# One-unit weight loads in a pool of nine 8 KB slots, low halves written over the raw weights, and biases kept packed in SBUF

## The chip, the cores and the metric

The kernel runs on one core of a Trainium2 chip. The metric is the device time of one execution in microseconds (us); the kernel before takes 1002.14 us (median of three runs, 1002.11 to 1003.67). Engines are named as in the profile: PE is TensorE's matmul stream and PEld its weight loads, DVE is VectorE, ACT is ScalarE, POOL is GpSimd and SP is SyncE, which issues most of the DMAs. PE's clock is granted at one of two levels, 1.2 or 2.4 GHz; the profile gives it as a share, 0.50 or 1.00.

## The reference, cut to what matters

A graph attention layer over 96 nodes, a mixture of eight experts, a graph convolution and an 8-bit product follow each other, each added to x. Nearly all bytes are the experts' weights: 8 x (2 x 1024 x 2736 + 2736 x 1024) float32 numbers, 269 MB.

```python
x = x + gnn_attention(layernorm(x), src, dst, edge_type)
xs = layernorm(x)
w, sel = top_k(dist(xs, centroid), 2); we = scatter(softmax(w), sel)
for e in range(8):
    h = silu(xs @ Wg[e] + bg[e]) * (xs @ W1[e] + b1[e])
    out = out + we[:, e:e + 1] * (h @ W2[e] + b2[e])
x = x + out
x = x + gcn(layernorm(x), W, b)
rhs_scale = max(abs(rhs), axis=0) / 127
q_rhs = clip(round(rhs / rhs_scale), -127, 127)
x = x + (q_lhs @ q_rhs) * lhs_scale * rhs_scale
```

## The kernel before

**Split products.** Each float32 weight w is used as w_hi (w rounded to PE's format, an ACT cast) plus w_lo = w - w_hi (a DVE subtraction), and an activation likewise as x_hi and x_lo. A product is three matmuls: x_hi w_hi, x_lo w_hi, x_hi w_lo.

**Steps and units.** An expert's 2736 hidden columns are cut into three groups (`GROUPS`): 1024, 1024 and 688 columns wide. Step t = 3 e + g computes gate and up for one group and the down product of the group before. The code writes a step as (e, s) with t = 3 e + s and s = 1, 2, 3. A step has 12 units j: 0 to 3 gate, 4 to 7 up (two 128-row blocks of the matrix, all columns of the group; `wide`), 8 to 11 down (two 128-row chunks of W2, for the last group also single chunks; `down`). A full unit is 128 partitions x 2048 numbers, 8 KB per partition, 1 MB. In the profile a step begins with `add_biases`, four matmuls of line L1435. The steps with s = 2 have the narrow gate and up units (128x1376); the steps with s = 3 have the shorter down part.

**The path of a unit.** SP loads raw weights into `ring` (L480 wide, L490 and L493 down); ACT casts into `w_hi` (`split`, L723); DVE subtracts into `w_lo` (`split`, L1061); PE multiplies (L1450, L1464) and then increments s_unit. `ring` has eight slots of 16 KB per partition. Three hold raw weights (RAW = 3), and one load fills one slot with two units, so 6 raw units fit. `w_hi` and `w_lo` have four buffers each, in four further slots; ACT may not start unit u until PE has done unit u - 4 (`s_unit`). SP may load into a raw slot only when DVE has subtracted both units of the load before in it (`raw_free`, a wait on `s_lo`). Slot 5 holds x_hi, x_lo, h_hi, h_lo and h_row.

**Biases.** `load_bias` on POOL (L569) loads one expert's biases from HBM in 12 small DMAs into `bias_raw`, each twice into neighbouring rows; ACT (`bias_high`, L728) writes the high part into the even rows and DVE (`bias_low`, L1066) adds the low part in the odd ones, each one 128x1368 instruction per expert, at the end of step s = 2 of the expert before. `add_biases` waits for it (`s_bias`), then multiplies two rows by ones.

**The 8-bit right-hand side.** Beside the experts one block of 128 columns is quantised per expert: SP loads `rblk` (L514, after all 12 loads of step s = 1); DVE takes the maxima over 8 blocks (`rhs_maxima`, L1147, in s = 2 after unit 5), POOL reduces over partitions (L606), DVE makes the scales (`rhs_scales`, L1152 to L1156, in s = 2 after unit 9), and POOL does the other four steps, 128x1024 each: multiply (L611), clip (L614), round (L616), cast to bf16 (L618).

**Order on the engines.** In a step DVE does `split` 4, `h_low` (L1141), `split` 5 to 10, `gated` (L1122, which makes h_row), `split` 11, in s = 2 `bias_low`, and `split` 0 to 3 of the next step; ACT has the same order of units with `h_high` (L744) and `silu_step` (L735). After the last step the down product of the last group (`x_hi`, `x_lo` hold its h) is followed by the graph convolution (L1424, weights in `wt`) and the 8-bit product.

Of the kernel before, what the change touches and what calls it, by code (L numbers as in the profile page):

```python
# [6 lines left out]
def gnn_moe_gcn_int8_kernel(nc, x_in, src_in, dst_in, etype_in, etw_in,  # L7
# [31 lines left out]
    SLOTS, SLOT, RAW = 8, HC * D, 3  # L39
# [68 lines left out]
    with ctx:  # L108
# [15 lines left out]
        bias_raw = sb("bias_raw", [P, FF // 2])  # L124
        bias = sb("bias", [P, FF // 2], F32R)
        ones_r = sb("ones_r", [P, N], F32R)
        odd = sb("odd", [P, 2])
# [124 lines left out]
        s_full = [sem(f"s_full{s}") for s in range(SLOTS)]  # L252
# [71 lines left out]
        BIAS_LOADS = 16 * 4 * NG  # L324
        ROW_LOADS = 16 * (len(VECTORS) + 1)
# [85 lines left out]
        def unit_number(t, j):  # L411

# [34 lines left out]
        def _(sp):  # L447
# [1165 lines left out]
```

## Time and profile before

The profiled execution is another one than the timed three: it took 1004.76 us, of which 1002.9 us lie between the first and the last instruction.

| | before |
|---|---|
| median of 3 runs | 1002.14 us |
| profiled execution, of which span | 1004.76 us, 1002.9 us |
| mean granted PE clock | 0.963 |
| PE busy | 939.1 us, 94% |
| DVE busy | 828.2 us, 83% |
| ACT busy | 583.2 us, 58% |
| POOL busy | 263.6 us, 26% |
| HBM read | 307.98 MB, 307 GB/s over the span |
| expert steps (first to last bias matmul) | 165.7 to 919.3 us |
| granted PE clock from 165 to 198 us | 0.86 |
| cast of a full unit on ACT (L723, mean) | 1.91 us |
| bias cast on ACT (L728, mean) | 1.43 us |
| maxima on DVE (L1147, mean) | 2.04 us |
| scales on DVE, three instructions (L1152, L1155, L1156) | 0.22 + 0.95 + 0.16 us |
| one DMA issue on SP | 0.37 us |

Busy is the time in which an engine had at least one instruction of the program running. A busy PE is not a PE at its peak, since the ends of matmuls are modelled. The mean clock counts a stretch at 1.2 GHz as 0.50. "Waits" are idle times of an engine with what ended them. The DMA share is the mean busy share of the core's 16 DMA engines.

### The profile page before, as it was taken

Reading aid. Unit: us, or ns where it says so; the run is one execution under the profiler, and the core shown is the slowest. Engines: PE = TensorE matmul, PEld = TensorE weight load, DVE = VectorE, ACT = ScalarE, POOL = GpSimd, SP = SyncE. Lnnn points to the kernel's source line nnn. Section 1 sums busy time; section 2 is a strip of 40 time slices with the busy share of each in tenths; the row PEclk is TensorE's granted clock in tenths of the full one; section 3 lists DMA queues with packets and bytes.
Section 4 is the critical chain, followed back from the end, with each engine's and each line's share of the span. In section 5 each row is a group of like instructions: output and inputs, shape, how many; then the busy total and the mean of one; then the engine's idle time right before and its main releaser. Section 6 shows DMA issues by size and latency. Waiting matters only on the chain.

```text
span 1002.9 us, 12677 instructions
## 1 busy us (share of the span) xinstructions
PE 939.1 (94%) x4746; PEld 692.6 (69%) x4746; DVE 828.2 (83%) x615; ACT 583.2 (58%) x486; POOL 263.6 (26%) x211
## 2 busy tenths in 40 slices
PE   4899998999899999998999999999999998999885
PEld 4899754668567866685668666866677666667653
DVE  4765776878987998899788988998899879988964
ACT  1021264666657766776677757776677657666630
POOL 6720000200700075007000840192029204200510
PEclk9779998899899999998999999999999999999977
DMA  9999985778899998999999989989998989899600
GB/s 258 323 235 212 252 298 201 282 268 324 308 334 354 350 368 319 367 350 333 333 378 349 356 327 344 401 317 367 325 396 305 384 308 377 324 374 359 238 1 16
DMA packets 117529, 308.74 MB, mean 308 GB/s; under 512 B 7900, under 2 KB 44912, under 8 KB 117504
## 3 DMA queue, kind: packets, MB, share of 16 engines
q1 hardware_dynamic: 98656, 293.22, 81.3%
q10 hardware_dynamic: 15360, 14.68, 6.4%
q0 software_dynamic: 3488, 0.50, 0.4%
q8 instruction: 16, 0.26, 0.1%
q14 instruction: 9, 0.07, 0.0%
HBM read 307.98 MB, written 0.39 MB: 307 GB/s over the span
## 4 chain that ended last, share of the span: by engine, by line
PE 33%; DVE 25%; DMA 24%; issue 11%; ACT 6%; ACTq 1%; DVEq 0%; SPq 0%
DMA ring<-in_L_ffn_W_dram 21%; PE bank L1450 18%; DVE w_lo L1061 15%; PE bank L1464 5%; ACT w_hi L723 4%; PE bank L1288 4%; DVE h_row L1122 2%; PE bank L1295 1%; DMA ring<-in_L_gnn_wiv_dram 1%; DMA ring<-in_L_gnn_wk_dram 1%; DVE bias L1066 1%; DVE ring L981 1%; DVE h_lo L1141 1%; PE bank L1424 1%; DMA ring<-in_L_gnn_wq_dram 1%
## 5 line engine op out<-in xcount | busy, mean ns | idle before, releaser
L1061 DVE TENSOR_TENSOR w_lo<-ring,w_hi 128x2048 fp32r<-128x2048 f32 (+2 forms) x288 | 612.4, 2163 | 102.4 <-ACT w_hi L723 102.2
L723 ACT CAST w_hi<-ring 128x2048 fp32r<-128x2048 f32 (+2 forms) x288 | 489.9, 1737 | 252.1 <-DMA ring<-in_L_ffn_W_dram 115.0
L1450 PE MATMUL bank<-w_hi,x_hi 128*96 128x512 f32 (+1 forms) x768 | 196.5, 378 | 0.0
L1450 PE MATMUL bank<-w_lo,x_hi 128*96 128x512 f32 (+1 forms) x768 | 193.9, 375 | 2.2 <-DVE w_lo L1061 2.1
L1450 PE MATMUL bank<-w_hi,x_lo 128*96 128x512 f32 (+1 forms) x768 | 192.9, 373 | 0.0
L1450 PEld LDWEIGHTS bank<-w_lo,x_hi 128*96 128x96 f32 x768 | 123.3, 164 | 43.8 <-DVE w_lo L1061 8.7
L1450 PEld LDWEIGHTS bank<-w_hi,x_lo 128*96 128x96 f32 x768 | 124.6, 164 | 37.4
L1450 PEld LDWEIGHTS bank<-w_hi,x_hi 128*96 128x96 f32 x768 | 120.8, 164 | 38.8 <-issue 4.4
L606 POOL PARTITION_ALL_REDUCE arena<-arena x8 | 17.1, 2134 | 454.1 <-DVE arena L1147 454.1
L1464 PE MATMUL bank<-w_lo,h_hi 128*96 128x512 f32 (+1 forms) x340 | 95.4, 399 | 7.3 <-DVE w_lo L1061 6.7
L611 POOL TENSOR_TENSOR arena<-arena 128x1024 f32<-128x1024 f32 x8 | 76.3, 9543 | 79.4 <-issue 71.5
L1464 PE MATMUL bank<-w_hi,h_hi 128*96 128x512 f32 (+1 forms) x340 | 94.4, 396 | 0.4 <-ACT w_hi L723 0.4
L1464 PE MATMUL bank<-w_hi,h_lo 128*96 128x512 f32 (+1 forms) x340 | 93.6, 394 | 0.0
L1464 PEld LDWEIGHTS bank<-w_lo,h_hi 128*96 128x96 f32 (+1 forms) x340 | 52.8, 161 | 37.8 <-DVE w_lo L1061 17.5
L1464 PEld LDWEIGHTS bank<-w_hi,h_hi 128*96 128x96 f32 (+1 forms) x340 | 53.8, 161 | 25.7 <-issue 2.7
L1464 PEld LDWEIGHTS bank<-w_hi,h_lo 128*96 128x96 f32 (+1 forms) x340 | 54.8, 161 | 24.1
L569 POOL DMA_DIRECT2D bias_raw<-in_L_ffn_bg_dram x48 | 26.0, 547 | 141.0 <-PE bank L1525 139.1
L1288 PE MATMUL bank<-aT,wt 128*128 128x96 f32 x384 | 50.9, 301 | 4.8 <-DVE wt L981 4.2
L679 ACT ACTIVATE arena<-bank,cols 128x96 f32<-128x96 f32 x40 | 10.3, 341 | 75.9 <-PE bank L1288 75.8
L1288 PEld LDWEIGHTS bank<-aT,wt 128*128 128x128 f32 x384 | 50.0, 216 | 5.4 <-DVE wt L981 4.3
L981 DVE STREAM_TRANSPOSE wt<-ring 128x4096 f32<-128x4096 f32 x7 | 31.1, 4441 | 22.6 <-DMA ring<-in_L_gnn_wv_dram 9.7
L616 POOL TENSOR_SCALAR arena<-arena 128x1024 f32<-128x1024 f32 x8 | 42.5, 5316 | 0.7
(213 smaller groups left out, 682.4 us busy)
## 6 DMA issues: line engine op xcount, KB each, us to landing
ring<-in_L_ffn_W_dram SPq DMA_DIRECT2D x72, 2048.0 KB, 9.4
ring<-in_L_ffn_Wg_dram SPq DMA_DIRECT2D x32, 2048.0 KB, 8.8
ring<-in_L_ffn_Wg_dram SPq DMA_DIRECT2D x16, 1376.0 KB, 9.0
ring<-in_L_ffn_W_dram SPq DMA_DIRECT2D x16, 1376.0 KB, 6.8
ring<-in_L_gnn_wo_dram SPq DMA_DIRECT2D x2, 2048.0 KB, 14.4
arena<-in_L_ffn_rhs_dram SPq DMA_DIRECT2D x8, 512.0 KB, 10.8
ring<-in_L_ffn_W_dram SPq DMA_DIRECT2D x8, 512.0 KB, 4.3
ring<-in_L_gnn_wq_dram ACTq DMA_DIRECT2D x16, 128.0 KB, 7.4
```

The lines of the kernel that those rows point to most:

```text
L569: nc.gpsimd.dma_start(rows[:, c0 // 2:c0 // 2 + w], v[e, c0 + i % 2 * w:c0 + (i % 2 + 1) * w].partition_broadcast(2)).then_inc(s_braw, 16)
L606: nc.gpsimd.partition_all_reduce(rinv[:, 1, :], rmax, P, RMAX).then_inc(s_rall, 1)
L611: nc.gpsimd.tensor_tensor(rblk, rblk, rinv[:, 0:1, :].to_broadcast([P, KD, P]), ALU.mult).then_inc(s_rq, 1)
L616: nc.gpsimd.tensor_scalar(rblk, rblk, ROUND, ROUND, ALU.add, ALU.subtract).then_inc(s_rq, 1)
L679: last = nc.scalar.activation(dst[:, k, :], obank[hf][:, c * N:(c + 1) * N], ACT.Identity, bias=cols[:, m * KD + k:m * KD + k + 1])
L723: nc.scalar.copy(hi, raw).then_inc(s_hi, 1)
L981: nc.vector.transpose(dst, src).then_inc(s_wt, 1)
L1061: nc.vector.tensor_tensor(lo, raw, hi.bitcast(F32), ALU.subtract).then_inc(s_lo, 1)
L1122: last = nc.vector.scalar_tensor_tensor(row, up_banks[hb][0:N, 0:w], dist[:, 7, bass.ds(e + s // NG, 1)], row, ALU.mult, ALU.mult)
L1288: last = nc.tensor.matmul(b[:, c * N:(c + 1) * N], w[:, k, col:col + P], src[:, k, :], start=(k == 0), stop=(k == KD - 1))
L1450: last = nc.tensor.matmul((gate_banks, up_banks)[kind][hb][0:N, 0:w], xp[:, k, :], part[:, i, hb * w:(hb + 1) * w], start=False, stop=(par ...
L1464: last = nc.tensor.matmul(acc_bank[hf][0:N, :], hp[rows, at, :], part[rows, i, hf * HALF:(hf + 1) * HALF], start=False, stop=(end and part ...
```

## The change

- **Loads of one unit.** RAW goes from 3 slots of two units to 9 slots of one unit (8 KB per partition) in ring slots 0 to 4. Each unit has its own DMA (1 MB instead of 2 MB) with its own semaphore (`s_raw`). ACT waits for each unit's DMA.
- **Low halves over the raw weights.** `w_lo[r]` is the raw slot r itself: DVE writes raw - w_hi in place. A raw slot is therefore free when PE has used the unit, and SP's wait goes from `s_lo` to `s_unit`: unit u is loaded after PE has done unit u - 9. `w_hi` keeps four buffers. `gcn_lo` is written over `wt`.
- **Start.** Units 0 to 7 are loaded as ring slots 0 to 3 come free; unit 8 after the wo products (`s_o`). ACT and DVE split four units instead of three before the layer norm.
- **Packed biases.** All experts' biases are loaded once (12 DMAs), split by two ACT copies and two DVE subtractions into `bias_hi` and `bias_lo` (96 rows), and each step's four two-row pieces are copied from SBUF to SBUF by POOL's DMAs (`spread_bias`, four per step) three steps ahead, into `bias` with one semaphore per group. `bias_high`, `bias_low` and `odd` go. `add_biases` waits on `s_bias[g]`.
- **The right-hand side.** The `rblk` load goes ahead of unit 8 of step s = 1; the maxima move to s = 1 after unit 9, the scales to s = 2 after unit 5. The multiply goes from POOL to DVE (in `rhs_scales`), round and cast from POOL to ACT (`rhs_round`, two activations in s = 2 after unit 9); the clip stays on POOL.
- **gcn_b** goes to row 0 of `h_row` after the last transposes of h (`s_tr`).

```diff
-    SLOTS, SLOT, RAW = 8, HC * D, 3
+    SLOTS, SLOT, RAW = 8, HC * D, 9
...
-        for u, slot in enumerate((EARLY_SLOT, EARLY_SLOT + 1, HSLOTS - 1, WT2_SLOT)):
-            ex_at[0] = slot * SLOT * 4
+        ex_at[0] = EARLY_SLOT * SLOT * 4
+        for u in range(UNITS):
             w_hi.append(expert_buffer(f"w_hi{u}", [UNIT], F32R))
-            w_lo.append(expert_buffer(f"w_lo{u}", [UNIT], F32R))
+        ex_at[0] = 0
+        for r in range(RAW):
+            w_lo.append(expert_buffer(f"w_lo{r}", [UNIT], F32R))
+        gcn_lo = nc.alloc_sbuf_tensor_at("gcn_lo", [P, KD, D], F32R, offset=ring_at + SLOTS * SLOT * 4)
...
+        def raw_slot(e, s, j):
+            t = NG * e + s
+            return (unit_number(t, j) if isinstance(t, int) else first_unit(s) + j) % RAW
+        def raw_loaded(e, s, j):
+            t = NG * e + s
             if isinstance(t, int):
-                return load_number(t, i) % RAW
-            return (1 + i) % RAW
-        def raw_loads(e, s, i):
-            t = NG * e + s
-            slot = raw_slot(t, i)
-            if isinstance(t, int):
-                n = load_number(t, i)
-                count = n // RAW + 1
-                if slot == 0 and n >= RAW:
-                    count += (n - 3) // 18
-                if t > LAST_STEP and i == 5:
-                    count += 1
-            else:
-                count = 6 * e + (6 * s - 2 + i) // RAW + 1
-                if slot == 0:
-                    count = count + e + (6 * s - 5 + i) // 18
-            return 16 * (count + RAW_HALVES[slot])
+                return 16 * (unit_number(t, j) // RAW + 1)
+            return 16 * (12 * NG // RAW * e + (first_unit(s) + j) // RAW + 1)
...
+            def load_next(e, s, j):
+                t = NG * e + s
+                sp.wait_ge(s_unit, unit_number(t, j) - RAW + 1)
+                load_unit(e, s, j)
...
+                for j in range(1, 12):
+                    if s == 1 and j == 8:
+                        sp.wait_ge(s_rq, 4 * e + 1)
+                        sp.dma_start(rblk, rhs_blocks[e]).then_inc(s_rblk, 16)
+                    load_next(e, s, j)
+                if not isinstance(e, int) or NG * e + s < LAST_STEP:
+                    load_next(e, s + 1, 0)
+            for j in range(8):
+                if j % 2 == 0:
+                    half_freed(LAST[j // 2])
+                load_unit(0, 0, j)
+            sp.wait_ge(s_o, 2 * LO + 2)
+            load_unit(0, 1, 0)
...
+            def spread_bias(t):
+                e, g = t // NG, t % NG
+                w = group_width(g) // 2
+                if t >= NG:
+                    pool.wait_ge(s_open, t - NG + 1)
+                for r, part in enumerate((bias_hi, bias_lo)):
+                    for hb in range(2):
+                        row = bias_row(e, g, 0, hb)
+                        nc.gpsimd.dma_start(bias[B * hb + r:B * hb + r + 2 * B + 1:2 * B, g, 0:w],
+                                            part[row:row + NE + 1:NE, 0:w]).then_inc(s_bias[g], 16)
...
+            def rhs_clip(e):
                 pool.wait_ge(s_rq, 4 * e + 2)
                 nc.gpsimd.tensor_scalar(rblk, rblk, INT8_MAX, -INT8_MAX, ALU.min, ALU.max).then_inc(s_rq, 1)
-                pool.wait_ge(s_rq, 4 * e + 3)
-                nc.gpsimd.tensor_scalar(rblk, rblk, ROUND, ROUND, ALU.add, ALU.subtract).then_inc(s_rq, 1)
-                pool.wait_ge(s_rq, 4 * e + 4)
-                nc.gpsimd.tensor_copy(blk_q, rblk).then_inc(s_rq, 1)
-                pool.wait_ge(s_rq, 4 * e + 5)
+            pool.wait_ge(s_blo, 1)
+            spread_bias(0)
+            spread_bias(1)
+            spread_bias(2)
             early_tenants_gone(pool)
             pool.sem_inc(s_rq, 1)
-            for e in range(NE):
-                pool.wait_ge(s_bias, e + 1)
-                if e < NE - 1:
-                    load_bias(e + 1)
-                else:
-                    nc.gpsimd.dma_start(bias_raw[0:1, 0:D], gcn_b.partition_broadcast(1)).then_inc(s_gcnb, 16)
-                rhs_reduce(e)
-                rhs_round(e)
+            for t in range(NG, LAST_STEP + 1):
+                spread_bias(t)
+                if t % NG == 1:
+                    rhs_reduce(t // NG - 1)
+                if t % NG == 2:
+                    rhs_clip(t // NG - 1)
+            rhs_reduce(NE - 1)
+            rhs_clip(NE - 1)
+            pool.wait_ge(s_tr, LAST_STEP + 1)
+            nc.gpsimd.dma_start(h_row[0:1, :], gcn_b.partition_broadcast(1)).then_inc(s_gcnb, 16)
...
+                act.wait_ge(s_raw[raw_slot(e, s, j)], raw_loaded(e, s, j))
                 u = unit_number(t, j)
                 if not isinstance(u, int) or u >= UNITS:
                     act.wait_ge(s_unit, u - UNITS + 1)
-                raw, hi, _ = unit_views(t, j, g)
+                raw, hi, _ = unit_views(e, s, j)
                 nc.scalar.copy(hi, raw).then_inc(s_hi, 1)
-            def bias_high(e):
-                act.wait_ge(s_braw, BIAS_LOADS * (e + 1))
-                nc.scalar.activation(bias[:, :], bias_raw[:, :], ACT.Copy, scale=odd[:, 1:2]).then_inc(s_bhi, 1)
+            def rhs_round(e):
+                act.wait_ge(s_rq, 4 * e + 3)
+                nc.scalar.activation(rblk, rblk, ACT.Copy, bias=ROUND).then_inc(s_rq, 1)
+                act.wait_ge(s_rq, 4 * e + 4)
+                nc.scalar.activation(rhs_q.rearrange("p k (b n) -> p b k n", n=P)[:, e, :, :], rblk, ACT.Copy,
+                                     bias=-ROUND).then_inc(s_rq, 1)
...
-                if s == 2 and more:
-                    act.wait_ge(s_open, t + 1)
-                    bias_high(e + 1)
                 for j in range(8, 12):
                     split(e, s, j)
+                    if s == 2 and j == 9:
+                        rhs_round(e)
...
+            dve.wait_ge(s_bhi, 2)
+            for hi, lo in zip(bias_parts(bias_hi), bias_parts(bias_lo)):
+                last = nc.vector.tensor_tensor(lo, lo.bitcast(F32), hi.bitcast(F32), ALU.subtract)
+            last.then_inc(s_blo, 1)
...
+                dve.wait_ge(s_rinv, e + 1)
+                nc.vector.tensor_tensor(rblk, rblk, rinv[:, 0:1, :].to_broadcast([P, KD, P]), ALU.mult).then_inc(s_rq, 1)
...
+                    if s == 1 and j == 9:
+                        rhs_maxima(e)
                     if s == 2 and j == 5:
-                        rhs_maxima(e)
-                    if s == 2 and j == 9:
                         rhs_scales(e)
                 gated(e, s)
                 split(e, s, 11)
-                if s == 2 and (not isinstance(t, int) or t < LAST_STEP):
-                    bias_low(e + 1)
...
-                pe.wait_ge(s_bias, e + s // NG + 1)
-                first = GROUPS[s % NG][0] * P // 2
+                pe.wait_ge(s_bias[s % NG], 64 * (e + s // NG) + 64)
                 for i in range(4):
                     rows = slice(B * i, B * i + 2)
-                    last = nc.tensor.matmul(tbank[i][0:N, 0:w], ones_r[rows, :], bias[rows, first:first + w],
+                    last = nc.tensor.matmul(tbank[i][0:N, 0:w], ones_r[rows, :], bias[rows, s % NG, 0:w],
```

## Rows read from the trace of the kernel before

**Rows 1.** Windows: length, busy PE PEld DVE ACT POOL (count), clock, DMA share, GB/s.

```profile
233.62:919.34 685.72, 670.72 (x3180) 483.95 (x3180) 607.87 (x372) 468.02 (x343) 200.75 (x108) 0.99 0.94 348
...
627.00:660.00 33.00, 32.47 (x179) 26.17 (x178) 30.73 (x23) 23.78 (x18) 11.62 (x2) 1.00 1.01 393
```

**Rows 2.** SP waits, whole span: total us, times, longest us.

```profile
SPq L480 <- DVE w_lo L1061: 452.4, 93, 16.3
```

**Rows 3.** ACT's waits from 166 to 958 us.

```profile
ACT w_hi L723 <- DMA ring<-in_L_ffn_W_dram: 115.0, 71, 3.9
...
ACT w_hi L723 <- PE bank L1450: 40.7, 30, 7.6
```

**Rows 4.** PEld's waits from 166 to 958 us.

```profile
PEld bank L1464 <- DVE w_lo L1061: 17.5, 26, 1.9
...
PEld bank L1435 <- DVE bias L1066: 8.2, 7, 1.6
```

**Rows 5.** Timeline of PE, starts of four steps: start us, us, instruction.

```profile
496.57 0.48 PE L1435 MATMUL bank<-bias,ones_r 2*96 2x512 f32 x4
...
531.16 0.40 PE L1435 MATMUL bank<-bias,ones_r 2*96 2x344 f32 x4
...
558.80 0.47 PE L1435 MATMUL bank<-bias,ones_r 2*96 2x512 f32 x4 [0.34 <-DVE bias L1066]
...
590.62 0.48 PE L1435 MATMUL bank<-bias,ones_r 2*96 2x512 f32 x4
```

**Rows 6.** DMA issues from 233 to 919 us: KB each, median us to landing.

```profile
ring<-in_L_ffn_W_dram SPq DMA_DIRECT2D x63, 2048.0 KB, 9.6
...
ring<-in_L_ffn_W_dram SPq DMA_DIRECT2D x7, 512.0 KB, 4.2
...
bias_raw<-in_L_ffn_bg_dram POOLq DMA_DIRECT2D x24, 4.0 KB, 4.9
```

**Rows 7.** Groups by shape: count, busy us, mean ns of one, idle before.

```profile
L1061 DVE TENSOR_TENSOR w_lo<-ring,w_hi 128x2048 fp32r<-128x2048 f32 x208 | 493.3, 2407 | 87.3 <-ACT w_hi L723 87.1
...
L1061 DVE TENSOR_TENSOR w_lo<-ring,w_hi 128x1024 fp32r<-128x1024 f32 x16 | 19.4, 1219 | 0.0
...
L723 ACT CAST w_hi<-ring 128x1024 fp32r<-128x1024 f32 x16 | 16.5, 1049 | 3.5 <-PE bank L1450 2.9 <-PE bank L1464 0.4
...
L1066 DVE SCALAR_TENSOR_TENSOR bias<-bias_raw,odd,bias 128x1368 fp32r<-128x1368 f32 x8 | 15.4, 1925 | 0.0
```

**Rows 8.** Timeline of PE where an expert ends, and the window behind it.

```profile
459.33 1.19 PE L1464 MATMUL bank<-w_lo,h_hi 128*96 128x512 f32 x4 [1.43 <-DVE w_lo L1061]
461.66 0.74 PE L1435 MATMUL bank<-bias,ones_r 2*96 2x512 f32 x4 [1.15 <-DVE bias L1066]
...
461.60:468.40 6.80, 6.74 (x22) 4.45 (x23) 6.80 (x4) 3.02 (x3) 6.44 (x3) 0.50 0.79 287
```

**Rows 9.** Timeline of DVE at the same place.

```profile
452.56 2.28 DVE L1061 TENSOR_TENSOR w_lo<-ring,w_hi 128x2048 fp32r<-128x2048 f32 x1
...
455.73 3.54 DVE L1061 TENSOR_TENSOR w_lo<-ring,w_hi 128x2048 fp32r<-128x2048 f32 x1
459.19 2.41 DVE L1066 SCALAR_TENSOR_TENSOR bias<-bias_raw,odd,bias 128x1368 fp32r<-128x1368 f32 x1
```

**Rows 10.** Timeline of POOL at the same place, and 100 us earlier.

```profile
457.22 2.95 POOL L614 TENSOR_SCALAR arena<-arena 128x1024 f32<-128x1024 f32 x1
460.25 4.87 POOL L616 TENSOR_SCALAR arena<-arena 128x1024 f32<-128x1024 f32 x1
...
358.20 14.87 POOL L611 TENSOR_TENSOR arena<-arena 128x1024 f32<-128x1024 f32 x1 [10.31 <-issue]
```

**Rows 11.** Timeline of PE at the start of the experts.

```profile
165.67 0.74 PE L1435 MATMUL bank<-bias,ones_r 2*96 2x512 f32 x4
```

**Rows 12.** Timeline of PE after the last step; chain piece just before.

```profile
952.55 1.53 PE L1464 MATMUL bank<-w_hi,x_hi 128*96 128x512 f32 x4 [3.87 <-DVE x_lo L1141]
...
944.79 6.98 DVE w_lo L1061 x2
```

More of the change, by code:

```diff
@@ L324, in gnn_moe_gcn_int8_kernel, with bias_row, bias_parts @@
         BIAS_LOADS = 16 * 4 * NG
+        def bias_row(e, g, kind, hb):
+            return (2 * g + hb) * 2 * NE + kind * NE + e
+        def bias_parts(v):
+            whole = 4 * 2 * NE
+            return v[0:whole, :], v[whole:12 * NE, 0:group_width(NG - 1) // 2]
         ROW_LOADS = 16 * (len(VECTORS) + 1)
@@ L476, in _ @@
                         sp.dma_start(dst, src).then_inc(s_full[s], 16)
-            def load_wide(e, g, a, slot, src):
-                c0, w = GROUPS[g][0] * P, group_width(g)
-                sp.dma_start(ring[:, slot, 0:HC * w].rearrange("p (k w) -> p k w", w=w),
-                             src[e, a * HALF:(a + 1) * HALF, c0:c0 + w].rearrange("(k p) w -> p k w", p=P)
-                             ).then_inc(s_full[slot], 16)
-            def load_down(e, g, b, slot):
-                first, last = down_chunks(g, 2 * b)[0], down_chunks(g, 2 * b + 1)[-1]
-                w = sum(CW[c] for c in range(first, last + 1))
-                whole, row = w // P, e * FF + first * P
-                rows = W2.rearrange("e f d -> (e f) d")
-                dst = ring[:, slot, :].rearrange("p (c d) -> p c d", d=D)
-                sp.dma_start(dst[:, 0:whole, :], rows[bass.ds(row, whole * P), :].rearrange("(c p) d -> p c d", p=P)
-                             ).then_inc(s_full[slot], 16)
-                if w % P:
-                    sp.dma_start(dst[0:w % P, whole, :], rows[bass.ds(row + whole * P, w % P), :]).then_inc(s_full[slot], 16)
@@ L517, in _, with load_unit @@
-            half_freed(LAST[0])
-            load_wide(0, 0, 0, 0, Wg)
-            half_freed(LAST[1])
-            load_wide(0, 0, 1, 1, Wg)
-            half_freed(LAST[2])
-            load_wide(0, 0, 0, 2, W1)
-            raw_free(3)
-            load_wide(0, 0, 1, 0, W1)
+            def load_unit(e, s, j):
+                t, kind = NG * e + s, j // 4
+                g = s - 1 if kind == DOWN else s % NG
+                raw, r = unit_views(e, s, j)[0], raw_slot(e, s, j)
+                if kind == DOWN:
+                    chunks_ = down_chunks(g, j - 8)
+                    w = sum(CW[c] for c in chunks_)
+                    part = W2.rearrange("e f d -> (e f) d")[bass.ds(e * FF + chunks_[0] * P, w), :]
+                    if w < P:
+                        raw, src = raw[:, 0, :], part
+                    else:
+                        src = part.rearrange("(c p) d -> p c d", p=P)
+                else:
+                    c0, w = GROUPS[g][0] * P, group_width(g)
+                    k0 = 2 * (j % 4) * P
+                    src = (Wg, W1)[kind][s // NG:NE][e, k0:k0 + 2 * P, c0:c0 + w].rearrange("(k p) w -> p k w", p=P)
+                sp.dma_start(raw, src).then_inc(s_raw[r], 16)
@@ L1084, in _ @@
             nc.vector.tensor_copy(aT[:, 0:HC, :], chunks(obank[0][:, 0:HC * N])).then_inc(s_aT0, 1)
[L1085 removed]
+            for j in range(4, 7):
                 split(0, 0, j)
@@ L1453, in wide, with down @@
                 last.then_inc(s_unit, 1)
-            def down(t, j, g, h, end=False):
-                _, hi, lo = unit_views(t, j, g)
+            def down(e, s, j, h, end=False):
+                t, g = NG * e + s, s - 1
+                _, hi, lo = unit_views(e, s, j)
                 for hp, part, ready in ((h[0], hi, s_hi), (h[1], hi, s_hi), (h[0], lo, s_lo)):
@@ L1538, in _ @@
             for j in range(8, 12):
-                down(t, j, NG - 1, (x_hi, x_lo), end=True)
+                down(NE - 1, NG, j, (x_hi, x_lo), end=True)
             pe.wait_ge(s_gcnb, 16)
```

146 lines of the change are left out of this document (48 added, 98 removed).

## The prediction

> **What bounds the kernel now.** I read the page's busy table first (PE 94%), and then asked where PE does not run at its own pace, since a busy PE need not be at its pace. The stretch of 21 steps from 233.62 to 919.34 us is seven experts long: 685.7 us, or 98.0 us per expert [rows 1]. Undisturbed steps of each kind stand in the starts of four successive steps [rows 5]: 34.59 us for the full step s = 1 (496.57 to 531.16), 27.64 us for s = 2 (531.16 to 558.80), 31.82 us for s = 3 (558.80 to 590.62). That is 94.05 us per expert and 658.4 us for seven, so 27.3 us of the stretch are not PE's own pace. These are what a change of buffers can win there.
>
> Who takes them is seen from the waits. PE's weight loads wait for DVE: 17.5 us for w_lo in the down product alone, and 8.2 us for the biases, which is 7 waits, one per expert [rows 4]. The place where an expert ends shows both in a row, 1.43 and 1.15 us, and then a window of 6.8 us in which PE's clock is granted at 0.50, that is 1.2 GHz [rows 8]. Half a clock over 6.8 us costs up to 3.4 us of PE work. At the experts' ends that cost no such window the price is the wait alone.
>
> Why DVE is late is not its load: 607.9 us busy of 685.7 [rows 1]. It waits for ACT, and ACT waits for weights: 115.0 us for one tensor's loads against 40.7 us for PE's buffers [rows 3]. Yet the DMAs are at a share of 0.94, and one window holds 1.01 with 393 GB/s [rows 1], so they are close to full but not full. SP waits 452.4 us for DVE's subtraction before it may load again [rows 2]. So there is a ring: a load lands after 9.6 us [rows 6], one cast (1.9 us; this and other short durations without a row stand in the table of the profile) and two subtractions of 2.28 us [rows 9] free its slot, 16.1 us in all. Three slots carry six units, which PE uses up in 6 x 34.59 / 12 = 17.3 us. Only 1.2 us of slack is in the ring, and whatever DVE does besides in that time (maxima 2.0, biases 1.9, waits for POOL) comes out of PE's time.
>
> **The ring after.** A slot is one unit and is held until PE is done: cast 1.9, subtraction 2.3, PE 2.9, together 7.1 us. Nine units last 25.9 us at PE's pace. That leaves 18.8 us for the landing, against 9.6 us measured for twice the size [rows 6]. When DVE is just ahead of PE, seven units can be on their way instead of five. When DVE is three units ahead, about five are, as before. So the gain is not a deeper ring at rest but one that refills after a disturbance. The number of DMA instructions doubles; at 0.37 us of SP for one per 2.9 us that is hidden. rblk is still loaded ahead of or behind the same number of bytes; its wait on `s_rq` (the block before, done over 20 units earlier) holds nobody. Only for the first block does the unit queued behind it wait, some 2 us with eight units of cover.
>
> **DVE.** Removed per expert: the bias instruction, 1.9 us [rows 7]. Added: the multiply, 128x1024, two operands in SBUF; nearest row 1.22 us [rows 7]. Contention: the full subtraction takes 2.28 us undisturbed [rows 9] and 2.41 in the mean of 208 [rows 7], so 0.125 x 26 = 3.3 us per expert are lost beside POOL, as in the subtraction of 3.54 us [rows 9] beside multiply and clip [rows 10]. Multiply, round and cast leave POOL, the clip stays; I let 1.0 us of 3.3 stand. Sum: -1.9 + 1.2 - 2.3 = -3.0 us on 86.8 us per expert. Most of what goes stood where the waits of [rows 8] are. What comes is put early in s = 2: scales 1.3, multiply 1.2 and a disturbance by the clip, 3.9 us together, and the units there are narrow (PE gains 0.3 us on each). If DVE isn't three units ahead at that place, PE waits up to 3 us. I price that at 0.7 us per expert, 5 us in all, between 0 and 2 us per expert.
>
> **ACT.** Minus 1.4 us (bias), plus two 128x1024 instructions at 1.05 us [rows 7]: +0.7 us per expert on an engine that is busy 468 of 686 us [rows 1]. `rhs_round` makes ACT wait for the clip, and the casts of units 10 on are queued behind it. The clip comes 2.6 us after DVE's unit 5 and takes 2.95 us beside DVE [rows 10]; ACT reaches the place only after PE has done unit 5 and the cast of unit 9. The cover is four units of PE, over 9 us; price 0.
>
> **Biases.** `spread_bias` lands three steps ahead; the 8.2 us of waits go whole, and with them the cause of the low clock in [rows 8]. What is late next there is w_lo, whose subtraction no longer stands behind POOL's multiply. The one place without cover is the first: PE needs the biases at 165.67 us [rows 11]. The four casts and subtractions and then the bias parts end on DVE near 158.4 us by the durations above, POOL issues until 160.8, and a small DMA lands after 4.9 us [rows 6]: 165.0 to 165.7. Between 0 and 2 us; I take 0.
>
> **After the last step** PE waits 3.87 us for x_lo, behind two subtractions that took 6.98 us [rows 12] instead of 4.5, since POOL's last block ran beside them; that block's multiply, round and cast are gone from POOL and its clip is done earlier, and the loads came earlier. The wait goes, and the low clock behind it, worth 1.5 us: I take 4.5 of 5.4 us. The rest of the tail and the start are unchanged.
>
> **The DMAs as the next bound.** 0.94 x 685.7 = 645 us at full share, against 658 us of PE: 98%. So PE stays the bound, barely.
>
> The Trainium skill ("DMA: Bandwidth & Descriptors", section "Bandwidth") speaks against this: it asks for at least 1 MiB per DMA and gives 78% of the peak at 1 MB, with a fixed part of 2.0 us; an estimate by its fit is 4.4 us for one unit alone against 6.8 us for two. By this case's rows the sum stays, as several transfers are under way at once; were they one at a time, the sum would be the slower rival below.
>
> The Trainium skill ("SBUF — State Buffer", section "SBUF: two separate sides") has VectorE instructions with two SBUF inputs and GpSimd instructions that read SBUF exclude one another for the whole instruction. The trace agrees (3.54 us for 2.28 beside POOL), and by it the multiply moved to VectorE removes a partner; the sum is the same.
>
> **Sum.** Steps: 27.3 - 5 = 22.3 us. Tail: 4.5 us. Together 26.8 us. The profiled execution of 1004.8 us (1002.9 of it span) becomes 978; it is 2.6 us above the median of the runs, so the median goes from 1002.1 to 975.
>
> **Rivals.**
> 1. *DVE stays late.* The inserts in s = 2 find DVE without a lead, PE waits 1.5 to 2 us per expert there, and a low clock follows now and then. For it: 86.8 us per expert on DVE is much, and after the change it is still 84 of 94. The gain is then half, 12 us: 990.
> 2. *The DMAs bind.* The full-share rate is 348 / 0.94 = 370 GB/s. If one-unit transfers bring it to 357, the steps take 239 MB / 357 = 669 us, a gain of 17 us and with the tail 21: 981.
> 3. *Slower: transfers of half the size move fewer bytes.* Place: the 16 DMA engines, in every step. It decides where the rate at full share falls under 348 GB/s. At 340 the steps take 702 us, +16 us; less the tail: 1014. For it: a 512 KB load lands after 4.2 us, a 2048 KB one after 9.6 [rows 6], so small ones are dearer per byte. Against: those times hold the queue of others, and the packets (rows of 4 KB) are the same.
> 4. *Slower: a starved clip.* POOL's multiply once took 14.87 us while DVE's subtractions followed each other without a pause [rows 10]. A clip as late as that would hold ACT some 12 us too long and PE some 7 us per expert: about 1030. Against: instructions with one input took 2.95 and 4.87 us there.
> 5. *It does not do what it says:* the 6% of free DMA share is not usable, and PE's waits keep their sum. Only the tail moves, and a late first bias takes some of it: 1001.
>
> **How the numbers follow.** Forecast 975 (968 to 981 with its own bounds): 0.60. Rival 1: 0.14. Rival 2: 0.11. Rival 3: 0.06. Rival 4: 0.03. Rival 5: 0.06. Lower end: all of 27.3, 5.4 and up to 5 us of low clock near the start (0.86 over the first 33 us in the table), 964. Upper end: beyond rival 1, 993; about 0.15 lie above. A measurement tells about 0.2% (2 us) from no change. Faster takes the forecast, rivals 1 and 2 and a part of 5: 0.87; same 0.04; slower 0.09.
>
> **What would show it.** PE's waits for w_lo and for the biases near 0 from step 2 on; every s = 3 step at 31.8; the mean subtraction near 2.32 us; SP waiting for PE instead of DVE; ACT waiting more for PE than for DMAs; a share of 0.97 or more. Wrong would be: DMA share at 1.0 with less than 365 GB/s (rival 2 or 3), a wait of ACT in front of the round of over 9 us (rival 4), waits for w_lo in s = 2 behind the multiply (rival 1), PE idle before the bias matmuls at 165 us.

## The result, and the profile after

The changed kernel takes 967.91 us (median of 4 runs, 965.50 to 969.89) against 1002.90 us (1002.11 to 1003.67, 4 runs) for the kernel before. The ratio is 0.966 with a 95% interval of [0.963, 0.969]. The profiled execution took 969.9 us, 968.2 of them span.

| | before | after |
|---|---|---|
| span of the profiled execution | 1002.9 us | 968.2 us |
| start of the steps (first bias matmul) | 165.67 | 167.74 |
| start of step 2 | 233.62 | 233.62 |
| start of step 23, the last | 919.34 | 889.60 |
| steps 2 to 22, seven experts | 685.72 us | 655.98 us |
| from the start of step 23 to the end | 83.6 us | 78.6 us |

So the 34.7 us are 29.7 in the steps and 5.0 behind them. Nothing came or went before 233.62 us, in sum: this execution reached the experts 2.1 us later (the profiled executions of all kernels here do so between 163.9 and 169.0 us), and its steps 0 and 1 were 2.1 us shorter. A second stretch of low clock, 3.4 instead of 6.8 us long, is worth up to 1.7 of these. That the two are equal is chance.

The same stretch as in [rows 1] in the changed kernel (window, length, busy PE, PEld, DVE, ACT and POOL with counts, clock, DMA share, GB/s):

```profile
233.62:889.60 655.98, 655.98 (x3179) 483.92 (x3178) 590.06 (x372) 478.13 (x350) 76.11 (x90) 1.00 0.98 365
```

PE is busy for all of it. DVE fell from 607.9 to 590.1 us, POOL from 200.8 to 76.1, and the same bytes in less time are 365 instead of 348 GB/s.

The starts of four successive steps, to be read beside [rows 5]:

```profile
480.28 0.48 PE L1416 MATMUL bank<-bias,ones_r 2*96 2x512 f32 x4
...
514.88 0.40 PE L1416 MATMUL bank<-bias,ones_r 2*96 2x344 f32 x4
...
542.13 0.47 PE L1416 MATMUL bank<-bias,ones_r 2*96 2x512 f32 x4
...
573.96 0.48 PE L1416 MATMUL bank<-bias,ones_r 2*96 2x512 f32 x4
```

They are 34.60 us (s = 1), 27.25 (s = 2) and 31.83 (s = 3), and all others of their kind from step 2 on agree within 0.25 us. Seven experts of 93.68 us are 655.8 us: nothing but PE's own pace is left.

Where the waits went. ACT's, from 166 to 930 us (beside [rows 3]):

```profile
ACT w_hi L712 <- PE bank L1431: 132.1, 143, 6.6
ACT w_hi L712 <- PE bank L1446: 73.5, 62, 1.7
```

SP's over the whole span (beside [rows 2]):

```profile
SPq L487 <- PE bank L1431: 382.0, 190, 10.2
SPq L487 <- PE bank L1446: 177.2, 88, 2.4
```

PE's weight loads' own longest waits (beside [rows 4]):

```profile
PEld bank L1416 <- issue: 11.2, 24, 2.5
...
PEld bank L1431 <- issue: 5.0, 23, 0.2
```

ACT no longer waits for any load, only for PE to free a w_hi buffer. SP waits for PE too. PE's waits for w_lo and for the biases are not in the list any more; "issue" is what the bias matmuls and one weight load cost in a step. The profile's chain of work that ended last says the same. After:

```profile
PE 86%; DVE 6%; DMA 3%; ACT 2%; issue 1%; ACTq 1%; SPq 0%; DVEq 0%
PE bank L1431 47%; PE bank L1446 24%; PE bank L1270 5%; PE bank L1277 3%; DVE w_lo L1046 3%; DMA ring<-in_L_gnn_wiv_dram 1%; PE bank L1455 1%; DMA ring<-in_L_gnn_wk_dram 1%; PE bank L1416 1%; PE bank L1406 1%; PE bank L1563 1%; DMA ring<-in_L_gnn_wq_dram 1%; ACTq L649 1%; PE bank L1310 1%; DVE ring L971 0%
```

Before, the same part of the page, which the prediction does not use:

```profile
PE 33%; DVE 25%; DMA 24%; issue 11%; ACT 6%; ACTq 1%; DVEq 0%; SPq 0%
DMA ring<-in_L_ffn_W_dram 21%; PE bank L1450 18%; DVE w_lo L1061 15%; PE bank L1464 5%; ACT w_hi L723 4%; PE bank L1288 4%; DVE h_row L1122 2%; PE bank L1295 1%; DMA ring<-in_L_gnn_wiv_dram 1%; DMA ring<-in_L_gnn_wk_dram 1%; DVE bias L1066 1%; DVE ring L981 1%; DVE h_lo L1141 1%; PE bank L1424 1%; DMA ring<-in_L_gnn_wq_dram 1%
```

### The profile page after: what moved, and what is told of

Its sections match the earlier page's. It is cut to its first block, busy times and chain, and to the rows that moved or that the text cites. A ratio compares the mean times of both kernels' runs of the same rounds, so it can differ in the third digit from the quotient of the medians.

```text
span 968.2 us, 13055 instructions
## 1 busy us (share of the span) xinstructions
PE 922.4 (95%) x4746; PEld 691.1 (71%) x4746; DVE 808.0 (83%) x615; ACT 594.6 (61%) x496; POOL 131.0 (14%) x198
## 4 chain that ended last, share of the span: by engine, by line
PE 86%; DVE 6%; DMA 3%; ACT 2%; issue 1%; ACTq 1%; SPq 0%; DVEq 0%
PE bank L1431 47%; PE bank L1446 24%; PE bank L1270 5%; PE bank L1277 3%; DVE w_lo L1046 3%; DMA ring<-in_L_gnn_wiv_dram 1%; PE bank L1455 1%; DMA ring<-in_L_gnn_wk_dram 1%; PE bank L1416 1%; PE bank L1406 1%; PE bank L1563 1%; DMA ring<-in_L_gnn_wq_dram 1%; ACTq L649 1%; PE bank L1310 1%; DVE ring L971 0%
## 5 line engine op out<-in xcount | busy, mean ns | idle before, releaser
L1046 DVE TENSOR_TENSOR w_lo<-ring,w_hi 128x2048 fp32r<-128x2048 f32 (+3 forms) x288 | 593.9, 2094 | 85.8 <-ACT w_hi L712 85.4
L712 ACT CAST w_hi<-ring 128x2048 fp32r<-128x2048 f32 (+3 forms) x288 | 495.6, 1739 | 205.6 <-PE bank L1431 132.1
L1431 PE MATMUL bank<-w_hi,x_hi 128*96 128x512 f32 (+1 forms) x768 | 194.1, 375 | 0.0
L1431 PE MATMUL bank<-w_hi,x_lo 128*96 128x512 f32 (+1 forms) x768 | 190.9, 370 | 0.0
L1431 PE MATMUL bank<-w_lo,x_hi 128*96 128x512 f32 (+1 forms) x768 | 190.4, 370 | 0.0
L1446 PE MATMUL bank<-w_hi,h_lo 128*96 128x512 f32 (+1 forms) x340 | 93.7, 394 | 0.0
L567 POOL DMA_DIRECT2D bias<-bias_hi x48 | 29.0, 609 | 445.6 <-PE bank L1416 317.5
L1446 PEld LDWEIGHTS bank<-w_hi,h_lo 128*96 128x96 f32 (+1 forms) x340 | 54.7, 161 | 24.1
L601 POOL PARTITION_ALL_REDUCE arena<-arena x8 | 21.2, 2648 | 220.0 <-DVE arena L1129 220.0
L971 DVE STREAM_TRANSPOSE wt<-ring 128x4096 f32<-128x4096 f32 x7 | 31.1, 4442 | 17.2 <-DMA ring<-in_L_gnn_wv_dram 8.0
L971 DVE STREAM_TRANSPOSE ring<-ring 128x4096 f32<-128x4096 f32 x6 | 26.7, 4443 | 18.8 <-PE bank L1270 5.5
L1104 DVE SCALAR_TENSOR_TENSOR h_row<-bank,dist,h_row 96x512 f32<-96x512 f32 (+1 forms) x48 | 30.8, 680 | 2.6 <-PE bank L1431 2.6
```

Of the source, the lines that this page charges most:

```text
L567: nc.gpsimd.dma_start(bias[B * hb + r:B * hb + r + 2 * B + 1:2 * B, g, 0:w], part[row:row + NE + 1:NE, 0:w]).then_inc(s_bias[g], 16)
L601: nc.gpsimd.partition_all_reduce(rinv[:, 1, :], rmax, P, RMAX).then_inc(s_rall, 1)
L712: nc.scalar.copy(hi, raw).then_inc(s_hi, 1)
L971: nc.vector.transpose(dst, src).then_inc(s_wt, 1)
L1046: nc.vector.tensor_tensor(lo, raw, hi.bitcast(F32), ALU.subtract).then_inc(s_lo, 1)
L1104: last = nc.vector.scalar_tensor_tensor(row, up_banks[hb][0:N, 0:w], dist[:, 7, bass.ds(e + s // NG, 1)], row, ALU.mult, ALU.mult)
```

## The experiments

"Steps 2 to 22" is always the stretch from the start of step 2 to that of step 23, and a ratio is against the kernel before as it ran beside it.

### Which half of the change: bias_rhs and ring_only

bias_rhs is the kernel before with the packed biases and the moved 8-bit steps. The loads stay as they were (the rblk load goes ahead of the down loads, so that it is there in time):

```diff
+            spread_bias(0)
+            spread_bias(1)
+            spread_bias(2)
...
-                if s == 2 and (not isinstance(t, int) or t < LAST_STEP):
-                    bias_low(e + 1)
...
+                    if s == 2 and j == 9:
+                        rhs_round(e)
```

> The kernel before with the packed biases and the moved steps of the 8-bit side alone; its three two-unit slots, freed by DVE's subtraction, stay. Theory R (the gain comes from a ring of loads that has slack): the waits for the biases go (8 us and some low clock) and the wait for x_lo after the last step (4 us), but DVE still paces the loads, so steps of 27 to 31 us remain where s = 2 and the time is 983 to 992 us. Theory D (the gain comes from taking work and POOL's interference off DVE): most of it comes here, 968 to 976 us.

995.9 us, ratio 0.993 [0.990, 0.996]. Its steps 2 to 22, and PEld's waits:

```profile
234.40:912.65 678.25, 664.73 (x3179) 480.19 (x3179) 581.29 (x370) 470.69 (x350) 75.99 (x90) 1.00 0.94 351
```

```profile
PEld bank L1473 <- DVE w_lo L1074: 20.4, 31, 1.0
PEld bank L1459 <- DVE w_lo L1074: 11.1, 15, 1.4
```

Before, the wide units' own line was

```profile
PEld bank L1450 <- DVE w_lo L1061: 8.7, 21, 1.0
```

678.3 us instead of 685.7: the waits for the biases are gone, but those for w_lo rose, from 17.5 us in [rows 4] to 20.4 in the down product and from 8.7 to 11.1 in the wide units. DVE has 26.6 us less to do than before and is still the one waited for. Theory D falls. The time is even above what theory R gave.

ring_only is the changed kernel with everything of the biases and the 8-bit side as before:

```diff
-            for t in range(NG, LAST_STEP + 1):
-                spread_bias(t)
+            for e in range(NE):
+                pool.wait_ge(s_bias, e + 1)
+                if e < NE - 1:
+                    load_bias(e + 1)
...
+                rhs_reduce(e)
+                rhs_round(e)
```

> The changed kernel with the biases and the 8-bit side as before: only the nine one-unit slots, freed by PE, with the low halves in place. Theory R: seven experts take 656 to 662 us as in the changed kernel, with waits for the biases where an expert ends at most 1 us each; 968 to 976 us. Theory D: DVE is late at each expert's end as before, 8 us of waits for the biases and the low clock behind them stay, 985 to 995 us.

969.6 us, ratio 0.966 [0.962, 0.970], the changed kernel's own. Its steps, its mean full subtraction and POOL's multiply:

```profile
233.31:891.18 657.87, 656.12 (x3179) 483.49 (x3178) 600.57 (x372) 474.17 (x343) 292.42 (x108) 1.00 0.98 364
```

```profile
L1034 DVE TENSOR_TENSOR w_lo<-ring,w_hi 128x2048 fp32r<-128x2048 f32 x208 | 477.8, 2333 | 50.6 <-ACT w_hi L699 50.1
...
L590 POOL TENSOR_TENSOR arena<-arena 128x1024 f32<-128x1024 f32 x8 | 190.7, 23843 | 87.7 <-issue 87.7
```

657.9 us, 1.9 us above the changed kernel, nearly all of it where the first of the seven experts begins (a step s = 2 of 28.74 us and a step s = 3 of 32.59). POOL has all its four 8-bit steps and the bias instruction of DVE stands where it stood, and yet PE keeps its pace. So work taken off DVE was worth about 2 us here, and 7 us in the old ring, each read from one execution.

POOL is busy 292 us, more than before with the same work, since its multiply takes 23.8 us in the mean (9.5 before). The subtractions take 2.33 us, 0.02 more than in the changed kernel: where the two engines meet, POOL pays nearly all of it here.

### Which part of the ring: units_apart and depth6

units_apart takes one thing over from the new ring, the size of a load. Raw weights have six one-unit slots (the same 48 KB per partition as before), freed by DVE; w_lo has its own buffers; biases and 8-bit side are as before.

```diff
-    SLOTS, SLOT, RAW = 8, HC * D, 3
+    SLOTS, SLOT, RAW = 8, HC * D, 6
...
-                sp.wait_ge(s_lo, 2 * n - 2 * RAW + 2)
+                sp.wait_ge(s_lo, unit_number(t, j) - RAW + 1)
+                load_unit(e, s, j)
```

> The kernel before with loads of one unit alone: six one-unit slots, each freed by DVE's subtraction of that unit, low halves in their own four buffers, biases and 8-bit side as before. Ring sum: landing 6 to 9 us, cast 1.9, subtraction 2.3, so 10 to 13 us against 17.3 us of PE for six units, 4 us or more of slack instead of 1.2. Theory R1 (size of a load decides the slack): 978 to 988 us. Theory R2 (only the number of slots, or who frees them, counts): 998 to 1003 us. Rival 3 of the prediction (smaller loads are dearer): 1005 us or more.

971.8 us, ratio 0.968 [0.965, 0.971]: better than any theory gave it. Its steps, and SP's waits:

```profile
234.56:892.37 657.81, 656.08 (x3180) 483.45 (x3180) 602.15 (x372) 474.41 (x343) 292.73 (x108) 1.00 0.98 364
```

```profile
SPq L476 <- DVE w_lo L1034: 588.9, 281, 14.7
```

The steps take 657.8 us. SP still waits for DVE all the time, as in [rows 2], and PE is at its pace. With the same memory for raw weights, the same releaser and the same work on every engine, loads of one unit brought 27.9 of the 29.7 us.

depth6 is the changed kernel with six slots instead of nine:

```diff
-    SLOTS, SLOT, RAW = 8, HC * D, 9
+    SLOTS, SLOT, RAW = 8, HC * D, 6
```

> The changed kernel with six slots instead of nine. Six units are 17.3 us of PE, less 7.1 us for cast, subtraction and PE, leaves 10.2 us for a landing that took 8.1 us with nine slots. If nine are needed for the slack: waits for w_lo come back, 975 to 990 us. If the size of a load and the unloaded DVE suffice: within 3 us of the changed kernel, 966 to 971 us.

983.0 us, ratio 0.980 [0.977, 0.983]:

```profile
232.60:897.71 665.11, 661.15 (x3180) 481.83 (x3179) 587.80 (x371) 482.13 (x350) 76.39 (x90) 1.00 0.97 360
```

```profile
ACT w_hi L715 <- DMA ring<-in_L_ffn_W_dram: 100.1, 110, 2.4
ACT w_hi L715 <- PE bank L1434: 46.2, 44, 7.6
```

665.1 us, and ACT waits 100 us for loads again. Low halves over the raw weights hold a slot until PE is done: six such slots are 7 us worse in the steps than six that DVE frees, though DVE has less to do in depth6. Seven or eight of them were not run. Nine of them (72 KB per partition) do the work of six and of four buffers for w_lo (80 KB).

### What about the pairs: pair_free, pair_land, pair_both

All three are units_apart, with one DMA and one semaphore per unit. pair_free asks for two units together when both slots are free; pair_land casts the first of a pair when both have landed; pair_both does both.

```diff
# pair_free
-                sp.wait_ge(s_lo, unit_number(t, j) - RAW + 1)
+                if j % 2 == 0:
+                    sp.wait_ge(s_lo, unit_number(t, j) - RAW + 2)
# pair_land
                 act.wait_ge(s_raw[raw_slot(e, s, j)], raw_loaded(e, s, j))
+                if j % 2 == 0:
+                    act.wait_ge(s_raw[raw_slot(e, s, j + 1)], raw_loaded(e, s, j + 1))
```

> units_apart (six one-unit slots freed by DVE, 971.8 us), with one thing put back: two units are asked for together, when DVE has subtracted both units that lay there before. Each still has its own DMA and its own semaphore. Theory L (what hurt was that two units had to land before the first could be cast): stays at 970 to 976 us. Theory F (what hurt was that a slot is freed by its second subtraction, 2.2 us after the first): 985 to 1003 us.

> units_apart with the other thing put back: SP asks for each unit as soon as its slot is free, but ACT casts the first unit of a pair only when both have landed. Theory L: 985 to 1003 us. Theory F: 970 to 976 us. If each alone costs little and only both together fill the ring, both kernels stay under 980 us.

pair_free: 976.9 us, 0.975 [0.968, 0.981]. pair_land: 974.0 us, 0.973 [0.966, 0.980]. Their steps in this order:

```profile
234.06:896.51 662.45, 657.20 (x3179) 483.15 (x3179) 613.22 (x372) 476.75 (x343) 239.02 (x108) 1.00 0.97 361
```

```profile
234.07:891.92 657.85, 656.13 (x3179) 483.51 (x3178) 613.70 (x372) 470.50 (x343) 247.26 (x108) 1.00 0.97 363
```

662.5 and 657.9 us. Neither L nor F, but the third case of the expectation: each half of the pairing alone costs little, 4.6 us or nothing in the steps.

> units_apart with both things put back: units are asked for in pairs when both slots are free (pair_free, 976.9 us), and the first unit of a pair is cast only when both have landed (pair_land, 974.0 us). What is left of the step from the kernel before is that a pair comes by two 1 MB DMAs, one behind the other, instead of one of 2 MB. Theory P (the pairing is the cause, in both its halves): 998 to 1004 us, as the kernel before. Theory M (one 2 MB DMA is itself slower to land or holds less in flight): 978 to 990 us.

1003.9 us, 1.002 [0.999, 1.006]. No gain is left in the time:

```profile
237.53:919.27 681.74, 665.13 (x3179) 482.74 (x3178) 606.73 (x372) 468.71 (x343) 169.35 (x108) 0.99 0.94 350
```

```profile
PEld bank L1441 <- DVE w_lo L1037: 15.0, 18, 1.9
PEld bank L1411 <- DVE bias L1042: 9.2, 7, 1.6
```

681.7 us, and the waits are like those of [rows 4], 15.0 us for w_lo in the down product and 9.2 us for the biases. So the pairing is worth 23.9 of the 27.9 us that units_apart brought in the steps. The other 4.0 us are not settled by a run; low clock, 6.8 us of it here and 13.7 us before, makes up to 3.4 of them. A unit lands as fast as in units_apart. First units_apart, then pair_both, KB and median us to landing:

```profile
ring<-in_L_ffn_W_dram SPq DMA_DIRECT2D x126, 1024.0 KB, 7.5
```

```profile
ring<-in_L_ffn_W_dram SPq DMA_DIRECT2D x122, 1024.0 KB, 7.6
```

So it isn't that a DMA of 2 MB is slow. It is the two waits on a pair, in sum. This can be read from the traces: the n-th load, cast and subtraction belong together, and a slot's next load is the sixth unit (or the third pair) after it. Means over steps 2 to 22, in us, rounded one by one:

| | landing | until the cast | cast | until the subtraction | subtraction | until the next load | in all |
|---|---|---|---|---|---|---|---|
| before (pairs) | 8.9 | 0.2 | 1.7 | 0.8 | 4.6 (two) | 0.1 | 16.3 |
| units_apart | 7.2 | 3.2 | 1.7 | 1.3 | 2.1 | 0.1 | 15.7 |
| pair_both | 7.3 | 2.3 | 1.7 | 1.1 | 2.2 | 1.6 | 16.2 |

PE at its own pace uses up six units in 655.98 / 42 = 15.6 us on average. In units_apart a landed unit lies for 3.2 us until ACT may cast it: that is the room in the ring. In pair_both the 2.3 us are none: the first unit of a pair waits 2.6 us, mostly for the second to land, the second 2.1 us, mostly for the first one's cast. And the first unit's slot waits 2.6 us more, for the second one's subtraction. Either wait alone nearly fits into the room, both together make a ring slower than PE. In the kernel before a pair was cast 0.2 us after it landed, so the ring had no room at all.

### The pace of the rings alone: light_before, light_apart, light_after, light_half

These leave out the products x_lo w_hi and h_lo w_hi in all units, so PE has a third less to do there:

```diff
-                for xp, part, ready in ((x_hi, hi, s_hi), (x_lo, hi, s_hi), (x_hi, lo, s_lo)):
+                for xp, part, ready in ((x_hi, hi, s_hi), (x_hi, lo, s_lo)):
...
-                for hp, part, ready in ((h[0], hi, s_hi), (h[1], hi, s_hi), (h[0], lo, s_lo)):
+                for hp, part, ready in ((h[0], hi, s_hi), (h[0], lo, s_lo)):
```

> The kernel before without the x_lo w_hi (and h_lo w_hi) products, so that PE does two thirds of its work per unit and cannot be the bound. It shows the pace of the old ring by itself. Ring sum of the prediction: 16.1 us for six full units, so some 90 us per expert and 940 to 970 us in all, with DMAs at a share well under 1. If PE was what held the kernel before (ring with plenty of room): under 900 us.

992.2 us, 0.991 [0.988, 0.995]. Its steps, and ACT's waits:

```profile
222.26:907.60 685.34, 540.35 (x2201) 339.20 (x2200) 606.05 (x372) 465.41 (x343) 211.60 (x108) 0.92 0.94 349
```

```profile
ACT w_hi L723 <- DMA ring<-in_L_ffn_W_dram: 119.6, 71, 4.4
ACT w_hi L723 <- DMA ring<-in_L_ffn_Wg_dram: 85.5, 40, 5.7
```

685.3 us, against 685.7 with the full work [rows 1], where 940 to 970 us in all had been expected from the prediction's sum. A third of PE's work taken away changes nothing, and the mean way round a slot is the same 16.3 us, part by part within 0.1. The old kernel's steps were not PE's pace with disturbances; in sum they were the ring's pace. (Step by step they differ: those with s = 3 take 30.4 to 31.1 us here and 31.8 or more before, those with s = 1 36.3 to 37.9 here and 34.6 to 37.4 before.) PE's clock was low for 109 us of these steps, but ACT waited only 14 us for PE against 205 for loads, so PE's clock hardly held the ring.

> units_apart without the x_lo w_hi and h_lo w_hi products: the pace of six one-unit slots by itself, beside 992 us for three two-unit slots (light_before) and 905 us for the new ring (light_after). DVE still has the biases and POOL's interference, 87 to 90 us per expert. If one-unit slots give the ring room enough: 920 to 945 us, DVE over 95% busy. If six slots with a cast and a subtraction bind: 950 to 975 us, ACT waiting for DMAs.

928.5 us, 0.928 [0.919, 0.936], from two runs:

```profile
223.44:850.93 627.49, 520.68 (x2199) 336.27 (x2198) 607.28 (x372) 473.80 (x342) 202.46 (x108) 0.93 0.99 380
```

627.5 us, DVE busy 607.3 of them (97%). Six one-unit slots let DVE run nearly without a pause.

> The changed kernel without the same products: the pace of the new ring by itself. If the DMAs are the next bound, as the share of 0.98 in the changed kernel says: 92 us per expert against 93.7, 950 to 960 us, share 0.99 or more at about 370 GB/s, ACT waiting for DMAs. If the share overstates how full they are: DVE becomes the bound at 84 to 87 us per expert, 895 to 920 us.

904.8 us, 0.903 [0.891, 0.915], two runs (898.2 and 911.3):

```profile
222.05:820.58 598.53, 509.28 (x2201) 335.29 (x2200) 580.47 (x372) 475.86 (x350) 88.90 (x90) 0.95 1.03 398
```

```profile
ring<-in_L_ffn_W_dram SPq DMA_DIRECT2D x127, 1024.0 KB, 12.0
```

598.5 us: DVE is busy 580.5 (97%) and the DMAs move 398 GB/s, with landings of 12.0 us. On average 4.5 MB are under way, against 2.5 MB in the changed kernel.

light_half is light_after with two DMAs of 512 KB for each unit:

```diff
-                sp.dma_start(raw, src).then_inc(s_raw[r], 16)
+                for k in range(2):
+                    sp.dma_start(raw[:, k:k + 1, :], src[:, k:k + 1, :]).then_inc(s_raw[r], 16)
```

The two units of an expert that hold a single chunk of rows are cut by columns instead, into rows of 2 KB.

> light_after with each unit loaded by two DMAs of half a unit (512 KB) into the same slot; ACT waits for both. It measures rival 3 of the prediction, that smaller transfers move fewer bytes, where the DMAs run at 399 GB/s. If size costs rate: under 380 GB/s over the steps and 925 us or more. If not: 390 to 400 GB/s and 896 to 912 us.

901.7 us, 0.901 [0.895, 0.907]:

```profile
222.31:820.70 598.39, 508.94 (x2199) 334.38 (x2198) 580.43 (x372) 476.65 (x350) 78.12 (x90) 0.95 1.03 397
```

```profile
ring<-in_L_ffn_W_dram SPq DMA_DIRECT2D x253, 512.0 KB, 10.8
```

397 GB/s in pieces of 512 KB against 398 in pieces of 1 MB, with 4.0 MB under way. DVE is 97% busy in both and sets the pace, so this shows that the smaller pieces cost nothing up to 398 GB/s, not what they would reach without DVE.

## Why the prediction was right, and where it was not

The forecast of 975 us was 7 us too slow; the measured 967.9 lies at the lower edge of the forecast's own 968 to 981, and in the range. By its steps:

- **PE's own pace** as the place where the gain ends: right. 94.05 us per expert were read from [rows 5], 655.98 / 7 = 93.71 are measured. The s = 2 step of 27.64 us still had a short wait in it; the free one is 27.25. Over seven experts PE's pace is 658.4 - 656.0 = 2.4 us better than read.
- **The residual** of 5 us for DVE's inserts in s = 2: it is 0. That term, the 2.4 us of the one before and 0.5 us in the tail (5.0 against 4.5) make the 7.9 us by which the sum was too small (34.7 against 26.8).
- **What bounds the kernel:** the step that failed as a reading, though not in its number. I took the ring to have 1.2 us of slack and PE to be the bound with disturbances by DVE. The way round of 16.1 us was about right: 16.3 are measured, 16.8 for the slots filled in s = 1. What I held against it was wrong: 17.3 us are six units of a full step s = 1, while an expert's 36 units take PE 93.7 us, 15.6 us for six. So the ring was slower than PE by 0.7 us for every six units, and light_before shows that it needs 97.9 us per expert with a third of PE's work gone as well. The number came out all the same because I had taken the whole difference between the measured 98.0 us and PE's 94.05 as what can be won, and that does not depend on who takes it. The chain of the page, with 24% of DMA and 25% of DVE against 33% of PE, pointed there.
- **Which part earns it:** I wrote that the gain was a ring that refills, because slots are freed later but there are more of them. The ring does refill, but by the size of a load (units_apart). Nine slots only pay for what writing in place costs (depth6). I had let "seven units can be on their way instead of five" stand for what refills it, and given the size of a load hardly a part. On average 2.5 MB were under way in the changed kernel's steps, and 3.0 MB before: fewer, not more.
- **DVE:** -3.0 us per expert forecast, (607.9 - 590.1) / 7 = 2.5 measured. The subtraction was to fall to 2.32 us and fell to 2.31; the multiply was to take 1.22 us and took 1.23; two ACT instructions 1.05 each and took 1.06; the clip 2.95 us or more and took 1.98:

```profile
L1046 DVE TENSOR_TENSOR w_lo<-ring,w_hi 128x2048 fp32r<-128x2048 f32 x208 | 475.3, 2314 | 66.3 <-ACT w_hi L712 66.1
...
L605 POOL TENSOR_SCALAR arena<-arena 128x1024 f32<-128x1024 f32 x8 | 15.8, 1975 | 83.2 <-issue 65.0 <-DVE arena L1140 18.2
...
L1140 DVE TENSOR_TENSOR arena<-arena 128x1024 f32<-128x1024 f32 x8 | 9.8, 1225 | 0.0
...
L717 ACT ACTIVATE arena<-arena 128x1024 f32<-128x1024 f32 x8 | 8.5, 1062 | 0.0
```

  The terms are right in size and worth 2 us by ring_only. The reason given for the faster subtraction is right only in part: it is 2.29 us in bias_rhs, where three steps left POOL, but 2.33 us in ring_only too, where none did. The waits for biases, which I called gone "whole" through `spread_bias`, go without it as well; they were the ring's lateness, seen at the instruction that happened to be last.
- **Biases at the start:** the first group of four was issued from 159.86 us:

```profile
159.86 1.12 POOL L567 DMA_DIRECT2D bias<-bias_hi  x2 [97.86 <-DVE bias_lo L1052]
160.98 1.06 POOL L567 DMA_DIRECT2D bias<-bias_lo  x2
```

They landed after 1.7 to 2.0 us (issues from 159.8 to 161.55 us, minimum, median and maximum) instead of the 4.9 I had taken:

```profile
DMA to landing us min/median/max: 1.7/1.8/2.0
```

PE began at

```profile
167.74 0.74 PE L1416 MATMUL bank<-bias,ones_r 2*96 2x512 f32 x4
```

  without a wait for them: 0, as taken.
- **The tail:** the wait of 3.87 us for x_lo [rows 12] became 0.81:

```profile
918.90 1.16 PE L1446 MATMUL bank<-w_hi,x_hi 128*96 128x512 f32 x4 [0.81 <-DVE x_lo L1123]
```

  That is 3.1 us of the 5.0 measured (4.5 forecast), and 0.9 more are a shorter wait for h_row. The 1.5 us for low clock are not borne out: it came 39 instead of 34 us after the start of step 23, and lasted 24.1 us in sum against 24.6. The last us is not assigned.
- **The DMAs as the next bound at 98%:** wrong. I divided 348 GB/s by the share of 0.94 and took 370 as full. light_after moves 398 with a share of 1.03. The share says that packets are under way, not how many more bytes would go if more were asked for. Nothing hung on it here, but rival 2 was priced by it.
- **Rival 1** (DVE stays late) is excluded by the waits, rival 2 by light_after, rival 3 by the 365 GB/s of the changed kernel itself, rival 5 by the waits and the time. Rival 4 would have shown as a wait of ACT in front of the round; among ACT's waits from 166 to 930 us none is for POOL. Its mechanism exists, though. With less for PE to do, in light_after, ACT does wait for the clip:

```profile
ACT arena L717 <- POOL arena L605: 17.5, 7, 7.7
```

  And the 14.87 us of POOL's multiply [rows 10] were no single case: its mean is 9.5 us before and 23.8 us in ring_only, while the clip, with one input, takes 1.9 to 3.0 us in the mean in every kernel.
- **The two rules of the Trainium skill.** The rule of "DMA: Bandwidth & Descriptors" (section "Bandwidth") that DMAs should have at least 1 MiB does not decide here: light_half moves 397 GB/s in DMAs of 512 KB. The page's table is for DMAs issued from GpSimd and gives the time of one; these are issued from SP, several under way at once. (The 2.0 us and the fit, which the prediction used with it, stand in the page's section "Anatomy of one DMA — SWDGE (gpsimd) path".) That of "SBUF — State Buffer" (section "SBUF: two separate sides"), that VectorE and GpSimd exclude one another, fits: in the old ring, with three of POOL's four steps gone, the mean subtraction fell from 2.41 to 2.29 us (bias_rhs). In ring_only nearly all of the price is POOL's.

## What to carry to other kernels

Before pricing waits, add up the way round a buffer: asked for, landed, used by each engine, freed, with every wait on a group and every other instruction in an engine's order in it, and compare it with what the consumer needs for as many buffers as there are, on average over all kinds of units and not for the largest alone. A kernel with a third of the consumer's work taken out tells in one run whether the ring or the consumer sets the pace. Waiting for a pair when it lands and freeing it as a pair are each cheap and together cost some 32 us here; where they can't be avoided, one of the two should be undone first.

## What the runs showed of the hardware

- 16 DMA engines reached 398 GB/s from HBM to SBUF on this core, over 598 us, where a share of 0.94 had gone with 348: the share of 0.94 was no sign of a ceiling near. The median 1 MB load landed after 12.0 us there, after 8.3 in the changed kernel.
- Loads of 512 KB and of 1 MB ran at the same 397 and 398 GB/s, with rows of mostly 4 KB and 2.7 KB in both and DVE 97% busy.
- POOL's multiply of two 128x1024 operands in SBUF took 2.5 to 30.7 us, 23.8 in the mean of 8, beside DVE's subtractions in ring_only, which took 2.33 us each; POOL's clip with one input took 1.9.
- Small SBUF-to-SBUF DMAs issued by POOL landed after 1.7 to 2.0 us at the start and after 3.7 to 6.5 us (median 4.9) beside the loads of the steps.
- PE kept its high clock through all 655.98 us in which it had no wait, where before there were two stretches of 6.8 us at the lower one, at pairs of waits of 1.41 and 1.16 us and of 1.43 and 1.15 us; light_before, with waits for w_lo everywhere, ran at a mean granted clock of 0.92 over the same steps.
